# A GNN with FFN layers on one core: the second attention layer's gathers add to rows that ScalarE filled, with three row buffers, and the gathers' loops are written out

### What does this kernel compute?

```python
ee = edge_attr @ W_edge.T
m = x @ W_n2m.T
q = (m @ Wq.T + bq).reshape(n, HEADS, OUTC)      # HEADS 4, OUTC 32
k = (m @ Wk.T + bk).reshape(n, HEADS, OUTC)
v = (m @ Wv.T + bv).reshape(n, HEADS, OUTC)
e = (ee @ We.T).reshape(-1, HEADS, OUTC)
kj = k[src] + e
alpha = jnp.einsum('ehc,ehc->eh', q[dst], kj) * scale
amax = jax.ops.segment_max(alpha, dst, num_segments=n)
expa = jnp.exp(alpha - amax[dst])
asum = jax.ops.segment_sum(expa, dst, num_segments=n)
alpha = expa / (asum[dst] + 1e-16)
msg = (v[src] + e) * alpha[..., None]
out = jax.ops.segment_sum(msg, dst, num_segments=n)
```

### Which lines change?

In `attend_edges`, ScalarE copies the edge embedding from PSUM into the keys' and the values' half of each row (`fill`), and the indirect DMA adds the table row to it (`compute_op=ALU.add`); VectorE's addition is gone. There are three row buffers and the edge embedding is made two blocks ahead. VectorE scales two heads instead of one and ScalarE two instead of three; ScalarE also writes the segment maps block by block (`map_segments`), and the copies of the last query and of `keep` are gone. All engines' programs of this loop are written out, block after block. In all three gather loops GpSimd's program is written out and reads the indices where they lie, without the copy and the wait for it.

```diff
@@ -943,14 +942,13 @@
 
         @block.gpsimd
         def _(pool):
-            with pool.Fori(0, turns) as i:
-                for h in range(2):
-                    gate(pool, done[h], i + 1, passed)
-                    pool.tensor_copy(ix[h][:], g.src[:, bass.ds((i * 2 + h) * BC, BC)]).then_inc(ixd, 1)
-                    gate(pool, ixd, i * 2 + h + 1, passed)
-                    for k in range(BC):
-                        pool.indirect_dma_start(zg[h][:, k, :], None, ztable,
-                                                bass.IndirectOffsetOnAxis(ap=ix[h][:, k:k + 1], axis=0)).then_inc(z_got[h], 16)
+            for t in range(2 * turns):
+                h = t % 2
+                pool.wait_ge(done[h], t // 2 + 1)
+                for k in range(BC):
+                    col = t * BC + k
+                    pool.indirect_dma_start(zg[h][:, k, :], None, ztable,
+                                            bass.IndirectOffsetOnAxis(ap=g.src[:, col:col + 1], axis=0)).then_inc(z_got[h], 16)
...
 GC = 4
-VH = 1
+VH = 2
...
@@ -1496,261 +1494,269 @@
 
 def attend_edges(nc, g, s, wedge, keep, reset, qfirst, kvtable, sums, last):
...
+    T = C // BC
+    KV = 3
+    AHEAD = KV - 1
...
-    kv = [s.sb(f"kv{h}", [P, BC, KW]) for h in range(2)]
+    kv = [s.sb(f"kv{k}", [P, BC, KW]) for k in range(KV)]
...
-    ix = [s.sb(f"ix{h}", [P, BC], U32) for h in range(2)]
...
         @block.gpsimd
         def _(pool):
-            with pool.Fori(0, turns) as i:
-                for h in range(2):
-                    gate(pool, done[h], i + 1, passed)
-                    pool.tensor_copy(ix[h][:], g.src[:, bass.ds((i * 2 + h) * BC, BC)]).then_inc(ixd, 1)
-                    gate(pool, ixd, i * 2 + h + 1, passed)
-                    for k in range(BC):
-                        pool.indirect_dma_start(kv[h][:, k, 0:2 * MSG], None, kvtable,
-                                                bass.IndirectOffsetOnAxis(ap=ix[h][:, k:k + 1], axis=0)).then_inc(got[h], 16)
-            for h in range(2):
-                pool.wait_ge(got[h], 16 * BC * turns)
+            for t in range(T):
+                pool.wait_ge(filled, (t + 1) * NG)
+                for k in range(BC):
+                    col = t * BC + k
+                    pool.indirect_dma_start(kv[t % KV][:, k, 0:2 * MSG], None, kvtable,
+                                            bass.IndirectOffsetOnAxis(ap=g.src[:, col:col + 1], axis=0),
+                                            compute_op=ALU.add).then_inc(got[t % KV], 16)
+            for k in range(KV):
+                pool.wait_ge(got[k], 16 * BC * ((T - k + KV - 1) // KV))
...
-            pe.sem_inc(e_ready, 2)
-            for h in range(2):
-                pe.sem_inc(ea_used[h], 1)
-            with pe.Fori(0, turns) as i:
-                for h in range(2):
-                    pe.wait_ge(ea_got[h], (i + 1) * 16)
-                    for gi, cols in enumerate(groups):
-                        n = h * NG + gi
-                        gate(pe, copied, i * (2 * NG) + (n + 1), pe_passed)
-                        for z, k in enumerate(cols):
-                            ins = pe.transpose(pt[n % 2][0:RAD, z * P:(z + 1) * P], ea[h][:, k, :], g.ident[:])
-                        ins.then_inc(turned, 1)
-                        pe.wait_ge(copied, i * (2 * NG) + (n + 3))
-                        pe.wait_ge(e_read, i * (2 * NG) + (n + 1))
-                        for z, k in enumerate(cols):
-                            ins = pe.matmul(pe_[gi][:, z * P:(z + 1) * P], eat[n % 2][:, z * P:(z + 1) * P], wedge[:],
-                                            start=True, stop=True)
-                        ins.then_inc(e_ready, 1)
-                    pe.sem_inc(ea_used[h], 1)
+            def turn(n):
+                t, gi = divmod(n, NG)
+                if gi == 0:
+                    pe.wait_ge(ea_got[t % 2], 16 * (t // 2 + 1))
+                if n >= 2:
+                    pe.wait_ge(copied, n - 1)
+                for z, k in enumerate(groups[gi]):
+                    ins = pe.transpose(pt[n % 2][0:RAD, z * P:(z + 1) * P], ea[t % 2][:, k, :], g.ident[:])
+                ins.then_inc(turned, 1)
+                if gi == NG - 1:
+                    pe.wait_ge(turned, n + 1)
+                    pe.sem_inc(ea_used, 1)
+
+            def embed(n):
+                gi = n % NG
+                pe.wait_ge(copied, n + 1)
+                if n >= NG:
+                    pe.wait_ge(filled, n - NG + 1)
+                for z, k in enumerate(groups[gi]):
+                    ins = pe.matmul(pe_[gi][:, z * P:(z + 1) * P], eat[n % 2][:, z * P:(z + 1) * P], wedge[:],
+                                    start=True, stop=True)
+                ins.then_inc(e_ready, 1)
+
+            turn(0)
+            for n in range(T * NG):
+                if n + 1 < T * NG:
+                    turn(n + 1)
+                embed(n)
 
         @block.scalar
...
-            def scale(i, h):
-
-                act.wait_ge(weighed[h], i + 2)
-                act.wait_ge(e_read, i * (2 * NG) + (h + 2) * NG)
+            def copy(n):
+                wide = len(groups[n % NG]) * P
+                act.wait_ge(turned, n + 1)
+                if n >= 2:
+                    act.wait_ge(e_ready, n - 1)
+                act.activation(eat[n % 2][:, 0:wide], pt[n % 2][0:RAD, 0:wide], ACT.Copy).then_inc(copied, 1)
+
+            def fill(t):
+                if t >= KV:
+                    act.wait_ge(done, t - KV + 1)
+                for gi, cs in enumerate(groups):
+                    act.wait_ge(e_ready, t * NG + gi + 1)
+                    to = kv[t % KV][:, cs[0]:cs[0] + len(cs), 0:2 * MSG].rearrange("p c (z m) -> p c z m", z=2)
+                    e = pe_[gi][:, 0:len(cs) * P].rearrange("p (c o m) -> p c o m", o=1, m=P).to_broadcast([P, len(cs), 2, P])
+                    act.activation(to, e, ACT.Copy).then_inc(filled, 1)
+
+            def map_segments(t):
+                if t >= 2:
+                    act.wait_ge(scored, t - 1)
+                cs = reset[:, cols(t)].rearrange("p (o c) -> p o c", o=1)
+                act.activation(fresh[t % 2][:, :, 1:], cs.to_broadcast([P, HEADS, BC]), ACT.Copy).then_inc(mapped, 1)
+                act.activation(until[t % 2][:, :, 1:BC], cs[:, :, 1:].to_broadcast([P, HEADS, BC - 1]),
+                               ACT.Copy).then_inc(mapped, 1)
+
+            def weigh(t):
+                act.wait_ge(scored, t + 1)
+                act.activation(wd[t % 2][:, :, 0:1], wd[t % 2][:, :, 0:1], ACT.Exp)
+                act.activation(kv[t % KV][:, :, 2 * MSG:].rearrange("p c h -> p h c"), wd[t % 2][:, :, 1:],
+                               ACT.Exp).then_inc(weighed, 1)
+
+            def scale(t, copies):
+                act.wait_ge(weighed, t + 1)
+                act.wait_ge(got[t % KV], 16 * BC * (t // KV + 1))
                 for k in range(BC):
                     for a in range(VH, HEADS):
-                        vv = kv[h][:, k, MSG + a * OUTC:MSG + (a + 1) * OUTC]
-                        ins = act.activation(vv, vv, ACT.Copy, scale=kv[h][:, k, 2 * MSG + a:2 * MSG + a + 1])
-                    ins.then_inc(scaled[h], 1)
-
-
-            copy(0, 0, range(NG))
-            with act.Fori(0, turns - 1) as i:
-                for h in range(2):
-                    copy(i + h, 1 - h, range(0, 2))
-                    weigh(i, h)
-                    scale(i, h)
-                    copy(i + h, 1 - h, range(2, NG))
-            copy(turns - 1, 1, range(0, 2))
-            weigh(turns - 1, 0)
-            scale(turns - 1, 0)
-            copy(turns - 1, 1, range(2, NG))
-            weigh(turns - 1, 1)
-            scale(turns - 1, 1)
+                        vv = kv[t % KV][:, k, MSG + a * OUTC:MSG + (a + 1) * OUTC]
+                        ins = act.activation(vv, vv, ACT.Copy, scale=kv[t % KV][:, k, 2 * MSG + a:2 * MSG + a + 1])
+                    ins.then_inc(scaled, 1)
+                    if copies and k % 3 == 2:
+                        copy(copies.pop(0))
+                for n in copies:
+                    copy(n)
...
+            for t in range(T):
+                if t + AHEAD < T:
+                    fill(t + AHEAD)
+                weigh(t)
+                if t + 2 < T:
+                    map_segments(t + 2)
+                ahead = t + AHEAD + 1
+                scale(t, [ahead * NG + gi for gi in range(NG)] if ahead < T else [])
...
-            def score(i, h):
-                turn = bass.ds((i * 2 + h) * HB, HB)
-                v.wait_ge(got[h], (i + 1) * (16 * BC))
-                ln.mark(v.tensor_copy(qlast[:], qd[h][:, BC - 1, :]))
-                for gi, cols in enumerate(groups):
-                    n = h * NG + gi
-                    nc_ = len(cols)
-                    part = kv[h][:, cols[0]:cols[0] + nc_, 0:2 * MSG].rearrange("p c (z m) -> p c z m", z=2)
```

(176 more changed lines are left out.)

30 lines of the change are left out of this document (9 added, 21 removed).

### What did one profiled run look like?

The page is one execution under the profiler, slowest core; times in us unless marked ns, Lnnn a source line. Parts: engine busy times, 40 slices in busy tenths (PEclk is TensorE's granted clock), DMA queues, the critical chain, the costliest instruction groups (busy, mean ns, idle before and its releaser), DMA issues. The chain is left out here.

```text
span 5644.8 us, 51557 instructions
## 1 busy us (share of the span) xinstructions
PE 2188.8 (39%) x8512; PEld 1622.2 (29%) x8512; DVE 3263.2 (58%) x9684; ACT 1565.5 (28%) x4608; POOL 3004.3 (53%) x3137
## 2 busy tenths in 40 slices
PE   0400000002318987445455452310566656566400
PEld 0300000001216763333333331110445544445300
DVE  4467677776893236888888886784322222222217
ACT  1133333332003321555555552102122212122100
POOL 3477777775000005666666664103477777777750
PEclk9855555556659998555555555655578877778755
DMA  2478887784008004555555552001311211111115
GB/s 78 99 266 299 300 293 290 291 301 156 22 8 367 0 12 138 196 192 195 191 194 198 187 196 73 16 0 37 59 36 40 42 35 38 40 38 40 35 49 194
DMA packets 248172, 739.70 MB, mean 131 GB/s; under 512 B 85474, under 2 KB 140556, under 8 KB 218412
## 3 DMA queue, kind: packets, MB, share of 16 engines
q1 hardware_dynamic: 111596, 487.98, 23.5%
q0 software_dynamic: 121760, 237.55, 15.8%
q10 hardware_dynamic: 14752, 13.51, 0.8%
HBM read 459.94 MB, written 278.91 MB: 131 GB/s over the span
## 5 line engine op out<-in xcount | busy, mean ns | idle before, releaser
L1958 POOL DMA_INDIRECT x1l_ge<-rtable,x1l_ix x1024 | 976.5, 954 | 328.4 <-issue 302.0
L1571 POOL DMA_INDIRECT g1e_kv<-kvtable,g1e_ix x782 | 819.0, 1047 | 261.4 <-issue 224.2
L952 POOL DMA_INDIRECT g0e_zg<-ztable,g0e_ix x782 | 769.1, 983 | 262.7 <-issue 225.8
L1593 PE MATMUL g1e_pe<-g_wedge,g1e_eat 64*128 64x128 f32 x1564 | 417.1, 441 | 588.0 <-ACT g1e_eat L1610 582.7
L1593 PEld LDWEIGHTS g1e_pe<-g_wedge,g1e_eat 64*128 64x128 f32 x1564 | 349.5, 323 | 685.0 <-ACT g1e_eat L1610 679.2
L1624 ACT ACTIVATE g1e_kv<-g1e_kv 128x32 f32<-128x32 f32 x2346 | 501.7, 307 | 4.9
L761 PE MATMUL car_pr<-car_diag,g_ones 128*128 128x128 f32 x24 | 9.5, 501 | 1227.0 <-DVE car_diag L716 1227.0
L2099 PE MATMUL x1l_ph<-x1l_xt,x1r_w 128*128 128x320 f32 x1280 | 383.9, 460 | 248.3 <-ACT x1l_ht L2143 247.7
L999 DVE SCALAR_TENSOR_TENSOR g0e_ob<-g0e_ob,g0e_wd,g0e_zg 128x256 f32<-128x256 f32 x782 | 380.8, 487 | 71.3 <-ACT g0e_zg L1022 12.7
L2109 PE MATMUL x1l_py<-x1r_w,x1l_ht 128*128 128x256 f32 x1600 | 366.2, 390 | 25.4 <-DVE x1l_yb L2015 25.4
L618 POOL DMA_INDIRECT qfirst<-g1p_q,qs_ai x50 | 49.1, 982 | 602.8 <-DVE qkv_out L1782 601.6
(11 more groups left out here) (439 smaller groups left out, 5084.7 us busy)
## 6 DMA issues: line engine op xcount, KB each, us to landing
gat_sums<-g0e_ob SPq DMA_DIRECT2D x46, 2193.0 KB, 8.3
g0e_ea<-in_edge_attr SPq DMA_DIRECT2D x46, 2176.0 KB, 13.9
msg_sums<-g1e_ob SPq DMA_DIRECT2D x46, 1156.0 KB, 4.2
qfirst<-f_zero SPq DMA_DIRECT2D x46, 1088.0 KB, 27.0
g1e_qd<-qfirst SPq DMA_DIRECT2D x46, 1088.0 KB
expert_outputs<-x1l_yb SPq DMA_DIRECT2D x40, 640.0 KB, 3.0
x1g_y<-expert_outputs SPq DMA_DIRECT2D x10, 2560.0 KB
g1e_ea<-in_edge_attr SPq DMA_DIRECT2D x46, 544.0 KB
```

The source lines that it names most:

```text
L952: pool.indirect_dma_start(zg[h][:, k, :], None, ztable, bass.IndirectOffsetOnAxis(ap=ix[h][:, k:k + 1], axis=0)).then_inc(z_got[h], 16)
L1571: pool.indirect_dma_start(kv[h][:, k, 0:2 * MSG], None, kvtable, bass.IndirectOffsetOnAxis(ap=ix[h][:, k:k + 1], axis=0)).then_inc(got[h], 16)
L1593: ins = pe.matmul(pe_[gi][:, z * P:(z + 1) * P], eat[n % 2][:, z * P:(z + 1) * P], wedge[:], start=True, stop=True)
L1958: pool.indirect_dma_start(ge[k][:, c, :], None, table, bass.IndirectOffsetOnAxis(ap=ix[k][:, c:c + 1], axis=0)).then_inc(got[k], 16)
```

### How long did it take before?

| | us |
|---|---|
| median of 3 runs | 5650.83 (5648.24 to 5651.38) |
| profiled execution, its own time | 5646.48 |
| span of its trace | 5644.8 |
| VectorE busy | 3263.2 (58%) |
| GpSimd busy | 3004.3 (53%) |
| TensorE busy (matmul) | 2188.8 (39%) |
| ScalarE busy | 1565.5 (28%) |
| stretch 268 to 1310, first layer's edges: GpSimd busy, VectorE busy, DMA share | 780.06, 726.98, 0.80 |
| stretch 2225 to 3446, second layer's edges: the same | 828.02, 1050.61, 0.57 |
| stretch 4081 to 5393, routing: the same | 983.14, 334.82, 0.19 |

### What did the forecast say?

GpSimd was taken to bound all three gather loops after the change; savings of 140 + 46 + 33 = 219 us gave 5432 us, raised to 5450 us for adding gathers' unknown cost, range 5400 to 5580 us.

### Faster or slower?

The kernel now needs 7.1% more time.

The changed kernel takes 6051.38 us (median of 4 runs, 6047.16 to 6054.55) against 5651.1 us for the kernel before in the same session: ratio 1.0708, 95% interval 1.069 to 1.0727. It is 7% slower, where 5450 us had been forecast.

The account below looks back on a forecast made before the run.

Parts of the forecast that it names:

- GpSimd's 22.7 us a block becomes the limit in place of VectorE's 26.15 us: Second layer: GpSimd's gathers with issue time set the pace instead of VectorE, 45 x (26.15 - 22.7) = 155 us saved.
- VectorE sheds 6.5 us a block, gains 0.7 and then needs near 20 us: Second layer: the addition with its waits for TensorE leaves VectorE, 6.5 us a block; a second head adds about 0.7.
- The first gather waits 15 us longer: Second layer's start: edges are loaded, turned, multiplied and copied first; about 15 us given back, leaving 140 of 155 us.
- The other two loops give 46 + 33 = 79 us: First layer and routing: GpSimd is already the limit; dropping index copy and its wait saves 46 and 33 us.
- The cost of an adding gather: Second layer's gathers: no row shows it; the likeliest time was put at 5450 us, above the summed 5432 us.
- the way to a slower kernel: Second layer: each adding gather costs GpSimd 0.6 us more, 782 x 0.6 = 469 us, about 5900 us; chance of slower 0.11.

### Why was the prediction wrong?

**The main cause.** A gather that adds to its destination costs GpSimd itself 0.6 us more, on the engine that the change made the limit. The prediction allowed 18 us in all for this term, and that is the step that failed. In the changed kernel the median of a gather is 1.551 us against 0.946, for 782 gathers 782 x 0.605 = 473 us. With the addition taken out of the gathers and all else of the change left in place, the median is 0.947 us and the kernel takes 5679.2 us instead of 6051.4: the addition costs 366 us (400.3 us above its own session's kernel before, against 34.5 us), nearly the whole loss of 400 us. The difference to 473 us is the held gathers told below, which raise the mean above the median by 782 x (1.308 - 0.947) = 282 us where gathers are plain and by 782 x (1.775 - 1.551) = 175 us where they add. With a break in VectorE's chain in both, adding against plain gathers is 5942.0 against 5524.9 us, 417 us. The price does not go by bytes: with rows of half the bytes an adding gather took the same 1.550 us. It made the same number of packets, 128, where a plain one of the full rows makes 32; whether the price goes by rows, packets or gathers is not shown, as every gather had 128 rows. It is not a backlog of the DMA engines either, for the loop's first adding gather took 1.61 us while they stood idle. The Trainium skill, "DMA: Bandwidth & Descriptors", section "SWDGE vs HWDGE vs iDMA", says that for DMAs issued from GpSimd a core of GpSimd computes the descriptors in software. That GpSimd is busy for each gather, and no less with half the bytes, agrees with that.

**The second cause, for which the prediction had no term.** In the changed kernel VectorE's chain of 34 row operations a block has hardly a break any more: a pair takes 0.53 us instead of 0.635, and each instruction starts before the one ahead has ended. (The chain's waits are the same as before; its program is written out and it reads `keep` where it lies, and which of the two took the breaks away was not tried.) As long as the chain runs unbroken, one gather in nearly every block stands still: 4.19 us long in the changed kernel and 4.72 us with plain gathers. It ends a fixed time after the last instruction before the chain stops to wait for ScalarE, 1.42 us in the changed kernel and 0.82 us with plain gathers. Making each pair wait for its own end brings a break of 0.03 us. With it the changed kernel falls from 6051.4 to 5942.0 us (102 us, each against its own session's kernel before), and the one with plain gathers from 5679.2 to 5524.9 us, though VectorE has more to wait. Shrinking the query load that is issued just before that gather from 1088 KB to 64 KB changed nothing (5680.0 us). The trace of the kernel before showed the sign. Of its gathers 45 lasted 2.3 to 2.9 us; one of these started inside the 128x2176 multiplication of two tiles in SBUF, took 2.39 us and ended 0.83 us after it. The additions with one input in PSUM held no gather (0.95 to 0.98 us beside them). The Trainium skill, "SBUF — State Buffer", section "Who interferes with whom", says that a VectorE instruction with two SBUF inputs contends with a GpSimd instruction that reads SBUF. That fits here, for the gather reads its indices there. The same section tells of `tensor_tensor` as not stalling DMA. This case's traces disagree for indirect gathers: one beside the 128x2176 `tensor_tensor` lasted up to 3.61 us instead of 1.55, and the measurement decides. That the indices' reading is what is held is an inference; the runs show only which instructions hold a gather and that breaks release it.

Point by point:

- *GpSimd's 22.7 us a block becomes the limit in place of VectorE's 26.15 us.* That GpSimd becomes the limit came as said: it waits 30.6 us for the first filled rows and never again. The size failed. GpSimd needs 35.4 us a block, since the 22.7 us was taken from plain gathers beside a VectorE chain with breaks. With both restored (plain gathers, a break in each pair) the gathers run 3336.3 - 2235.5 = 1100.8 us from first to last start, 23.96 us a block, and the kernel takes 5524.9 us, 119 us less than before the change. That kernel leaves the edge embedding out of keys and values.
- *VectorE sheds 6.5 us a block, gains 0.7 and then needs near 20 us.* Near enough: its busy time fell by 272 us, 5.9 us a block, the second head cost 0.55 us, and of the 35.4 us of a block VectorE waits 778.5 / 46 = 16.9 us for gathers, which leaves 18.5 us. (The 6.5 us leave out the addition's last 256 columns, 0.7 us a block with their wait.)
- *The first gather waits 15 us longer.* GpSimd waited 30.6 us for the first filled rows, against 6.1 us for the block's start before: 24.5 us, so this estimate was 10 us short.
- *The other two loops give 46 + 33 = 79 us.* With the change made there alone, 39 us (ratio 0.993, 0.9917 to 0.9944): 15 us in the first layer and 23.5 us in the routing. This step failed too: it counted the whole wait for the index copy as gain. But a gap of 0.30 us lies between any two gathers and takes its place, and in the first layer GpSimd then waits 21.4 us for VectorE, so it was the limit only by a little.
- *The cost of an adding gather.* The prediction said that no row showed it, allowed 18 us for it, and named 0.6 us more as the way to a slower kernel, at 5900 us. The measured 0.605 us is that case, and the kernel is 151 us slower still: among other things VectorE's chain, with no breaks, costs 102 us more and the other loops give 40 us less than counted. The mistake was the weight: the change put an operation of unknown price, 782 times, on the engine that the same change made the limit, and that case got a chance of one in nine.

**What of the change is worth having.** Of the kernels here that compute the whole result, one is faster than the kernel before: with the other two gather loops alone changed it takes 5605.7 us, ratio 0.993. With the embedding added by VectorE again, and three buffers and written-out programs kept, the kernel takes 5657.8 us, ratio 1.0025 (1.0016 to 1.0035). GpSimd is the limit there with 0.3 us of waiting for rows, and the held gathers use up the gain. That kernel with breaks in VectorE's chain was not run.

What stays open: why one gather passes beside the unbroken chain with 1.62 us and the next is held to the chain's end, why an adding gather is cut into one packet for each row, and whether that cutting is what GpSimd's 0.6 us pays for.

### What carries over to other kernels?

Before work goes from a compute engine into a DMA's own addition, measure one such DMA on the engine that issues it, above all where that engine becomes the limit. Price it by the number of such DMAs and not by their bytes, and see whether the packets split. Where GpSimd issues indirect DMAs beside VectorE, a stretch of VectorE instructions with both inputs in SBUF and no break between them can cost GpSimd more than the breaks cost VectorE: look for gathers that end a fixed time after VectorE's last instruction, and try a wait that breaks the chain.

When the depth of a prefetch is changed, go through the queue that issues the loads: a load asked for too early holds all that stand behind it (here 793 us of VectorE's waiting, when the embedding was made one block ahead and the edge attributes were still asked for four blocks ahead).

### What did the runs show of the hardware that was not expected?

- An indirect gather of 128 rows that adds takes GpSimd 1.55 us, one that overwrites 0.95 us; rows of 512 or 1024 bytes make no difference to the first. With rows of 1 KB the adding one moves in 128 packets, the plain one in 32.
- VectorE instructions with both inputs in SBUF, run back to back, can hold a gather until they stop. A plain gather then ends 0.82 us after the last of them (2906.70 + 0.34 = 2907.04 us, the gather's end 2907.86), one that adds 1.43 us after (2910.11 + 2.42 = 2912.53, the end 2911.61 + 2.35 = 2913.96). With a break of 0.03 us in each pair of instructions, no gather beside the chain was held.
- With plain gathers the kernel became 154 us faster, 5679.2 to 5524.9 us, through one wait more in VectorE's inner loop.
